# Group 0's front of three attentions: the first two projection jobs begin one row tile sooner with their casts kept together, and the last jobs' steps come between the first blocks of maxima

**Trace summary.** One profiled execution on the slowest core, in us unless ns is written; L12 is line 12 of the kernel. 1 busy time (PEld: TensorE's weight loads), 2 busy tenths in 40 slices (PEclk: granted clock), 3 DMA queues, 4 the chain that ended last, 5 costly groups with the idle time before them and its releaser, 6 DMA issues. The chain is left out here.

```text
span 2020.7 us, 33175 instructions
## 1 busy us (share of the span) xinstructions
PE 1747.2 (86%) x12196; PEld 958.3 (47%) x12196; DVE 1367.1 (68%) x2953; ACT 1054.5 (52%) x1845; POOL 243.4 (12%) x389
## 2 busy tenths in 40 slices
PE   7878989989998998987776898988999899898777
PEld 5633437534443763436462343753344376343646
DVE  6758835388883648838764883638888464883876
ACT  6443664436667443665344366443666744365544
POOL 0020220000000000235142022000000000123514
PEclk9878999979999998998887899997999999799888
DMA  7036000321100136000003700022110012700010
GB/s 229 29 110 101 2 25 22 91 59 35 34 3 1 44 86 105 2 1 1 27 27 87 124 3 6 40 69 78 38 30 7 2 44 77 114 2 1 1 31 22
DMA packets 60670, 91.59 MB, mean 45 GB/s; under 512 B 12725, under 2 KB 46565, under 8 KB 59749
## 3 DMA queue, kind: packets, MB, share of 16 engines
q1 hardware_dynamic: 60504, 89.42, 18.6%
HBM read 65.04 MB, written 23.56 MB: 44 GB/s over the span
## 5 line engine op out<-in xcount | busy, mean ns | idle before, releaser
L1545 DVE TENSOR_REDUCE mx<-ps 128x1 f32<-128x512 f32 (+4 forms) x1248 | 731.6, 643 | 137.2 <-PE ps L1319 112.2
L1523 ACT ACTIVATE probs<-ps 128x1024 f32<-128x1024 f32 (+3 forms) x640 | 492.4, 823 | 360.2 <-PE ps L1340 259.5
L1313 PE MATMUL ps<-arena_k,arena_q 61*128 61x512 bf16 (+7 forms) x1536 | 419.2, 347 | 25.0 <-DVE mx L1545 17.5
L1340 PE MATMUL ps<-arena_q,arena_k 99*128 99x512 bf16 (+7 forms) x1536 | 346.3, 333 | 26.4 <-ACT probs L1523 9.4
L1313 PEld LDWEIGHTS ps<-arena_k,arena_q 96*128 96x128 bf16 (+1 forms) x1536 | 128.0, 99 | 321.6 <-DVE mx L1545 231.9
L1373 PE MATMUL ps<-probs,v_aug 128*9 128x512 f32 (+7 forms) x2560 | 272.8, 499 | 1.6 <-ACT u_sb L1511 1.3
L1319 PE MATMUL ps<-masks 64*128 64x128 bf16 (+5 forms) x1120 | 191.0, 240 | 0.0
L1340 PEld LDWEIGHTS ps<-arena_q,arena_k 99*128 99x128 bf16 (+1 forms) x1536 | 115.5, 96 | 138.8 <-ACT probs L1523 62.7
L680 ACT ACTIVATE sd<-var 128x1 f32<-128x1 f32 x144 | 29.2, 203 | 231.1 <-DVE var L633 231.1
L1585 DVE RECIPROCAL rec<-ps 128x16 f32<-128x16 f32 x64 | 16.1, 251 | 156.4 <-PE ps L1382 156.4
L1234 POOL TENSOR_SCALAR_AFFINE_SELECT probs<-probs 128x256 f32<-128x256 f32 x160 | 64.9, 411 | 453.7 <-ACT probs L1523 452.4
(11 more groups left out here) (189 smaller groups left out, 2940.1 us busy)
## 6 DMA issues: line engine op xcount, KB each, us to landing
parts_scratch<-arena_q SPq DMA_DIRECT2D x30, 384.0 KB, 3.9
arena_q<-parts_scratch SPq DMA_DIRECT2D x72, 128.0 KB, 7.8
wL_lo<-wlo_scratch SPq DMA_DIRECT2D x4, 2144.0 KB, 7.8
parts_scratch<-attn_tok SPq DMA_DIRECT2D x12, 384.0 KB, 2.8
arena_k<-parts_scratch SPq DMA_DIRECT2D x12, 384.0 KB, 7.1
wA<-in_wA SPq DMA_DIRECT2D x3, 1024.0 KB, 7.2
arena_q<-parts_scratch SPq DMA_DIRECT2D x48, 64.0 KB, 2.7
arena_k<-parts_scratch SPq DMA_DIRECT2D x12, 256.0 KB, 8.8
```

What stands on the lines that cost most here:

```text
L1313: mm = pe.matmul(bank[:, h, :], aug_q[r0:r0 + rows1, s, t // 4, slot + h, t % 4 * P:(t % 4 + 1) * P], aug_k[r0:r0 + rows1, s, half, slot + ...
L1340: return pe.matmul(ps[:, bank + a, 0:N], aug_k[r0:r0 + rows2, s, j // 4, slot, j % 4 * P:(j % 4 + 1) * P], aug_q[r0:r0 + rows2, s, c, slot ...
L1523: act.activation(prob(i)[:, :, 0:N], ps[:, b:b + 2, 0:N], ACT.Exp, scale=scale).then_inc(exp_done, 1)
L1545: dve.tensor_reduce(mx[:, g % 2, half, t, h0:h0 + per], ps[:, bank, 0:per * n].rearrange("p (h n) -> p h n", h=per), AX, ALU.max).then_inc ...
```

**Timings so far.**

| | before |
|---|---|
| median of 3 runs | 2021.89 us |
| the profiled execution's own time | 2022.86 us |
| its span in the profile | 2020.7 us |
| mean granted TensorE clock | 0.935 |
| TensorE busy | 1747.2 us (86%) |
| VectorE busy | 1367.1 us (68%) |
| ScalarE busy | 1054.5 us (52%) |
| block maxima, line 1545, all groups | 731.6 us, 1248 operations |

**Computes.**

```python
x = x + attn_a(layernorm(x))     # A: Q, K = rope(multilora(x)); softmax(QK'/4) V; Wo
x = x + ffn(layernorm(x))        # weights looked up in a table of 16 values
x = x + attn_b(layernorm(x))     # B: scores += c_i - c_j, c = cumsum(log_sigmoid(x Wf + bf))
x = x + ffn(layernorm(x))
x = x + attn_c(layernorm(x))     # C: qkv = x W + b; softmax(QK'/4) V; W_out + b_out
x = x + tern_ffn(layernorm(x)); x = x + scan(layernorm(x)); x = x + tern_ffn(layernorm(x))
```

**Patch.** In the row tiles of the three attention segments the next stage's first work is issued from tile step 7 on instead of step 8. It no longer is the first two entries of the list of jobs but a list of its own: in B and C both jobs 0 and 1 with all remainders and casts, in A their projections, copies and rotations. The gates' scores and logarithms stand ahead of job 2. The steps of the last jobs (in B and C the projections of jobs 6 and 7 and seven remainders, in A the last rotation and five remainders) leave the list of jobs and are issued behind blocks 0, 2, 4 and 6 of group 0's maxima. In A the order of the job's banks changes from 4, 5, 0, 1 to 0, 1, 4, 5.

```diff
@@ -597,8 +597,8 @@
                         late(pe)
                     if kind != "load" and t < TILES:
                         project(t)
-                    if norms and t >= TILES:
-                        next_job(pe, t - TILES)
+                    if norms and t >= jobs_from:
+                        next_job(pe, t - jobs_from)
                     if norms and t >= lag:
                         turn(t - lag)
 
...
@@ -988,25 +988,43 @@
 
             JOBS = [(a, dt, c) for dt in range(KD) for c in range(CHUNKS) for a in range(2)]
             FIRST = len(JOBS) // KD
-            late = 1 if rope else 0
-            PE_JOBS, ACT_JOBS = [], []
-            for n in range(len(JOBS) + 2 + 2 * late):
-                PE_JOBS += [("qk", n), ("rot", n - 1), ("rest0", n - 1 - late), ("rest1", n - 2 - late)]
+            if rope:
+                PE_EARLY = [[("qk", 0)], [("qk", 1), ("rot", 0)], [("rot", 1)], []]
+                ACT_EARLY = [[("copy", 0)], [("copy", 1)], [], []]
+                PE_JOBS = [("rest0", 0), ("rest0", 1), ("qk", 2), ("rest1", 0), ("rest1", 1)]
+                ACT_JOBS = [("high", 0), ("high", 1), ("mid", 0), ("mid", 1), ("copy", 2), ("low", 0), ("low", 1)]
+            else:
+                PE_EARLY = [[("qk", 0)], [("qk", 1)], [("rest0", 0), ("rest0", 1)], [("rest1", 0), ("rest1", 1)]]
+                ACT_EARLY = [[("high", 0)], [("high", 1)], [("mid", 0), ("mid", 1)], [("low", 0), ("low", 1)]]
+                PE_JOBS, ACT_JOBS = [], []
+            SPLIT = len(JOBS) if rope else 6
+            PE_STEPS, ACT_STEPS = {}, {}
+            for n in range(3 if rope else 2, len(JOBS) + 4):
                 if rope:
-                    ACT_JOBS += [("mid", n - 3), ("low", n - 4), ("high", n - 2), ("copy", n)]
+                    pe_step = [("qk", n), ("rot", n - 1), ("rest0", n - 2), ("rest1", n - 3)]
+                    act_step = [("mid", n - 3), ("low", n - 4), ("high", n - 2), ("copy", n)]
                 else:
-                    ACT_JOBS += [("high", n), ("mid", n - 1), ("low", n - 2)]
-            PE_JOBS, ACT_JOBS = ([(what, n) for what, n in a if 0 <= n < len(JOBS)] for a in (PE_JOBS, ACT_JOBS))
+                    pe_step = [("qk", n), ("rest0", n - 1), ("rest1", n - 2)]
+                    act_step = [("high", n), ("mid", n - 1), ("low", n - 2)]
+                pe_step, act_step = ([(what, m) for what, m in a if 2 <= m < len(JOBS)] for a in (pe_step, act_step))
+                if n < SPLIT:
+                    PE_JOBS += pe_step
+                    ACT_JOBS += act_step
+                else:
+                    PE_STEPS[n], ACT_STEPS[n] = pe_step, act_step
             FIRST_C = len([b for b in PASS1 if b[0] == 0 and b[5] < 4])
             rest = [("v", t) for t in range(TILES)]
             FRONT = [rest.pop(0) for _ in range(3 if bias else 1)]
             for b in range(len(PASS1)):
                 FRONT.append(("max", b))
+                if b % 2 == 0 and SPLIT + b // 2 in PE_STEPS:
+                    FRONT.append(("step", SPLIT + b // 2))
                 if b % 2 == 1 and rest:
                     FRONT.append(rest.pop(0))
+            assert 2 * (len(JOBS) + 3 - SPLIT) < FIRST_C
 
             START = len(PASS1) + EARLY
-            job_banks, early_banks = ((4, 5, 0, 1), (2, 3)) if rope else ((2, 3, 4, 5), (0, 1))
+            job_banks, early_banks = ((0, 1, 4, 5), (2, 3)) if rope else ((2, 3, 4, 5), (0, 1))
 
             def p1_bank(i):
 
...
@@ -1273,13 +1292,40 @@
                 act.wait_ge(rem2, n + 1)
                 cast(act, n, 2)
 
-            ACT_STEPS = {"copy": copy_out, "high": cast_high, "mid": cast_mid, "low": cast_low}
-
-            def act_project(act, n):
-                what, job = ACT_JOBS[n]
-                ACT_STEPS[what](act, job)
-
-            def pe(pe, skip):
+            DO = {"copy": copy_out, "high": cast_high, "mid": cast_mid, "low": cast_low}
+
+            def rotate(pe, n):
+
+                pe.wait_ge(f_ready, n + 1)
+                if n == 2:
+                    before.wait_turned(pe, TILES)
+                if n >= 4:
+                    pe.wait_ge(cast3, n - 3)
+                pe.matmul(ps[:, job_bank(n), :], rot[:], f[:, n % 2], start=True, stop=True).then_inc(r_ready, 1)
+
+            def rest(pe, n, part):
+
+                pe.wait_ge((cast1, cast2)[part], n + 1)
+                pe.matmul(ps[:, job_bank(n), :], minus_idb[:], pt[n][:, part], start=False, stop=True,
+                          skip_group_check=True).then_inc((rem1, rem2)[part], 1)
+
+            def pe_step(pe, what, n):
+                if what == "qk":
+                    pe_project(pe, n)
+                elif what == "rot":
+                    rotate(pe, n)
+                else:
+                    rest(pe, n, 0 if what == "rest0" else 1)
+
+            def pe_early(pe, i):
+                for what, n in pl.PE_EARLY[i]:
+                    pe_step(pe, what, n)
+
+            def act_early(act, i):
+                for what, n in pl.ACT_EARLY[i]:
+                    DO[what](act, n)
+
+            def pe(pe):
 
                 n1, n_blocks, n2 = [0], [0], [0]
 
...
@@ -1429,22 +1460,18 @@
                                        start=(k == 0), stop=(k == KD - 1))
                     mm.then_inc(v_ready, 1)
 
-                for what, n in PE_JOBS[skip:]:
-                    if what == "qk":
-                        if n == 2 and gates:
-                            gate_scores()
-                        pe_project(pe, n)
-                    elif what == "rot" and rope:
-                        rotate(n)
-                    elif what == "rest0":
-                        rest(n, 0)
-                    elif what == "rest1":
-                        rest(n, 1)
-                        if n == FIRST - 1 and gates:
-                            gate_carry()
+                if gates:
+                    gate_scores()
+                for what, n in PE_JOBS:
+                    pe_step(pe, what, n)
+                    if (what, n) == ("rest1", FIRST - 1) and gates:
+                        gate_carry()
                 for what, n in FRONT:
                     if what == "v":
                         token_values(n)
+                    elif what == "step":
+                        for job in pl.PE_STEPS[n]:
+                            pe_step(pe, *job)
                     else:
                         pass1(0, n)
                 turn_max(0)
...
@@ -1494,13 +1521,16 @@
                     act.wait_ge(gact, 3)
                     act.activation(g_log, g_log, ACT.Ln, bias=1.0).then_inc(gact, 1)
 
-                for i in range(skip, len(ACT_JOBS)):
-                    act_project(act, i)
-                    if ACT_JOBS[i] == ("low", 1) and gates:
-                        gate_logs()
-                if not bias:
-                    for t in range(TILES):
-                        keep_values(t)
+                if gates:
+                    gate_logs()
+                for what, n in ACT_JOBS:
+                    DO[what](act, n)
+                for what, n in FRONT:
+                    if what == "v" and not bias:
+                        keep_values(n)
+                    elif what == "step":
+                        for kind, job in pl.ACT_STEPS[n]:
+                            DO[kind](act, job)
                 if gates:
                     act.wait_ge(gstored, 64)
 
...
@@ -1697,8 +1727,8 @@
                         r1.pe(pe, hid.pe_job)
                         for n in range(EARLY_HID, hid.n):
                             hid.pe_job(pe, n)
-                    (r2 if ffn else r1).pe(pe, lambda pe, i: att.pe_project(pe, i) if i < EARLY_JOBS else None)
-                    att.pe(pe, EARLY_JOBS)
+                    (r2 if ffn else r1).pe(pe, att.pe_early, jobs_from=JOBS_FROM)
+                    att.pe(pe)
 
                 @block.scalar
                 def _(act):
```

More of the change, by code:

```diff
@@ L548, in pool, with pe @@
                     pool.tensor_tensor(x[:, t, :], x[:, t, :], bias[i], ALU.add).then_inc(biased, 1)
-            def pe(pe, next_job=lambda pe, i: None, late=None):
+            def pe(pe, next_job=lambda pe, i: None, late=None, jobs_from=TILES):
                 def bring(t):
@@ L669, in dve, with act @@
                         keep_rest(t - lag)
-            def act(act, next_job=lambda act, i: None, late=None):
+            def act(act, next_job=lambda act, i: None, late=None, jobs_from=TILES):
                 def keep_in(t):
@@ L703, in act @@
                         root(t - 1, 1)
-                    if norms and t >= TILES:
-                        next_job(act, t - TILES)
+                    if norms and t >= jobs_from:
+                        next_job(act, t - jobs_from)
                     if norms and t >= lag:
@@ L1026, in plan @@
             pl.JOBS, pl.FIRST, pl.START, pl.p1_bank, pl.p1_before = JOBS, FIRST, START, p1_bank, p1_before
```

(11 more changed lines are left out.)

**Effect.** The kernel now needs 1.2% more time.

| | before | after |
|---|---|---|
| median | 2022.51 us | 2046.22 us (2042.89 to 2049.14, 4 runs) |
| ratio | | 1.0116, 95% interval 1.0099 to 1.0132 |
| span in the profile | 2020.7 us | 2040.8 us |
| mean granted clock of TensorE | 0.935 | 0.929 |

The kernel became slower by 1.16%, 23.7 us. The busy times hardly moved: TensorE has 1751.5 us (1747.2 before), VectorE 1367.3 us (1367.1), ScalarE 1055.4 us (1054.5). Most of the loss is waiting.

What follows compares the result with a forecast made beforehand. VectorE paces each front from the first 512-wide blocks, so the moment TensorE reaches them decides. Per row B +6.5, C +1, A -2, for two rows: +11 us on 2021.9, or 2033; likeliest 2032 us, range 2016 to 2043.

Steps and rivals of the forecast that it cites:

- B's steps behind block 0: Attention B: block 0 stays near 395, TensorE idles, two jobs and seven remainders move behind it: +6.5 us per row.
- Attention C: C's front: tail waits (1.3 us) vanish, extra cast waits push job 2 back some 3 us: about +1 us per row.
- strongest way to the other side: Block 0 starts 3 to 4 us sooner in A, C; each gains 4 us per row, B costs 2: 2010 us.
- Attention A: A's front: last rotation comes behind block 0, job 2 begins about 1.4 us later; 2 us gained per row.
- The beginning in B: Attention B: carry and gate split start about 2.5 us later, so block 0, waiting for the gates' DMA, stays near 395.

Runs made afterwards that it cites:

- The steps alone: Kernel before with the steps of the last jobs moved between the first blocks in A and C only: 2030.17 us, ratio 1.0041.
- the new beginning alone: Changed kernel with all steps of the last jobs ahead of block 0 in A, B and C, earlier start and casts kept: 2029.22 us, ratio 1.0045.

**Why the prediction was right in direction and too small.**

**The main cause, B's steps behind block 0: foreseen, sized too low.** The change made the kernel slower by 23.7 us (1.16%), and in the traces B's two fronts (from the last row tile's statistics to the end of group 0's maxima) hold 18.8 us of 20.1. TensorE can't start block 0 before the gates have come back from DRAM, 27.4 us behind the last tile's statistics before and 27.5 us after. The last two of the eight projection jobs, 6 and 7, used to run in that time; now TensorE is idle there for 8.92 us and does them later, in front of the 28 maxima that VectorE takes without a pause. With B's steps put ahead of block 0 again and the rest of the change kept, B's fronts fell from 62.9 and 63.3 us to 54.9 and 55.2 us and the kernel from 2046.2 to 2032.1 us; the steps of B moved alone, in the kernel before, made 2038.4 us of 2023.6 us. The prediction named this mechanism and put 6.5 us a row on it; it was 9.4 us. This term is the step that failed first.

**What that term left out: the price of job 6.** The moved work was reckoned as two projections of 2.1 us and seven remainders, 5.8 us, and 0.7 us for a lower clock. In the first row's timeline the moved steps add 7.8 us behind block 0. Job 6 took 3.78 us there, not about 2: TensorE had stood idle for 8.92 us, and the granted clock was 0.50, its lower level of 1.2 GHz. The 1.88 us that the prediction took for both jobs had been read from job 7. The kernel before ran job 6 at 0.50 too, in 3.65 and 3.68 us in the two rows, behind 2.04 us of idle time; there it lay ahead of block 0 and cost nothing. With B's steps moved alone, the low clock ended sooner in the first row than in the second: job 6's step kept the next block back 1.2 us less, and the front grew by 8.5 us and not 9.6 us.

**And the blocks themselves.** In B a block works on 64 of the 128 partitions, and two neighbours overlap on TensorE. A step behind every even block keeps the two of a pair apart, and the first eight blocks took 1.6 us more than before in the first row. The prediction counted only the steps' own time. With 7.8 us this makes the 9.4 us. With the steps moved behind the odd blocks B's fronts took 60.3 us in both rows, 2.7 and 3.0 us less, of which 1.7 us in the first row are the blocks.

**Attention C: the number near, the reason short.** Predicted was +1 us a row, from a later job 2 against vanished waits in the tail; measured were 0.0 and +0.4 us. Below it lie two larger effects that cancel. The steps alone cost C 6.3 and 6.8 us, since a wait of 6.42 us for the first chunk's DMA appears ahead of block 0; the new beginning alone costs 1.8 us; together, the beginning's earlier stores let block 0 start 4.9 us sooner and take the wait away, and the moved steps use up those 4.9 us behind it (4.8 us). The prediction saw an unbroken TensorE there and did not ask which DMA would come next behind it. Its strongest way to the other side had block 0 start 3 to 4 us sooner; that much happened, and C gained nothing by it.

**Attention A: the second step that failed.** Predicted was a gain of 2 us a row; the trace has -0.8 and +1.7 us, together 4.9 us worse than the forecast, nearly as much as the 5.8 us that B's term was short in its two rows. The later steps do gain 2.0 and 1.6 us by themselves. The new beginning takes it back: alone it cost 0.9 and 3.8 us. Job 2 began 2.5 and 3.1 us later against the last tile's statistics, not 1.4 us, because the remainders of jobs 0 and 1 now stand ahead of it and the first waits for its cast (2.2 us in both rows), for which ScalarE finishes the tiles first. In the second row job 2 then took 2.87 us at a granted clock of 0.62, in the first 1.88 us at 1.00, which is what parts the two fronts (59.3 and 60.7 us).

**The beginning in B: the claim holds, its ground does not.** The prediction said that the gates' chain starts 2.5 us later and that block 0 therefore stays. The gates' split in fact started at the same distance from the last tile's statistics, 17.72 us against 17.34 us: ScalarE had the logarithms done 12.3 us behind those statistics and not 15.7 us, since they now stand ahead of the casts; and the loads of chunk 0 did not come sooner either (14.84 us against 14.67 us), though the stores were issued 3.3 us sooner. The constant rows, six DMAs issued just ahead, held the stores for 7.8 us; issued behind chunk 0's loads they left a wait of 2.8 us. Then the gates' loads had to wait for the rows, and the kernel took 2051.4 us.

**The sum.** Predicted were 2 x (6.5 + 1 - 2) = +11 us and a range up to 2043 us; the fronts gave 18.8 us in B and 1.3 us in A and C together. The forecast of slower was right, the size less than half of what was measured, and 2046.2 us lies outside the range. Of the 9.1 us that the sum was short by the traces, B's term is 5.8 us and A's 4.9 us, and C's gave 1.6 us back. The rest of the measured 23.7 us, some 3.6 us, isn't in the two traces: the one of the changed kernel is of the fastest of its four executions, 2042.9 us.

**Open.** The new beginning alone gives 12.0 us in its trace and 5.6 us in its median; with the spread of single executions and two rows that differ (A +0.9 and +3.8 us), the cost is only known to be a few microseconds. No run holds the clock up with the rest unchanged, so its share is read from job 6 and job 2 at either level. Why the medians of some of these kernels lie further from the kernel before than their fronts do (8.5 us against 3.2 us with B's steps put back) isn't known. Storing and loading the gates ahead of the constant rows wasn't tried.

**What to carry to other kernels.**

Work that stands ahead of a wait may be what hides it: before it is moved behind the wait, reckon when the awaited DMA lands, also where the trace shows no wait at all, as in C, where 6.42 us came up from nothing. Move such work only together with what makes the DMA land sooner, and check that it does land sooner; here stores issued 3.3 us sooner behind 832 KB of other DMAs in the same queue brought the loads no sooner. Price moved work by its own row, at the clock that it will find, and not by that of its neighbour (3.65 us and 1.88 us here). And where the next stage is paced by another engine, put nothing into the stretch that feeds it unless that stretch has idle time of its own.

**What the runs showed that was not expected.**

- Two neighbouring groups of matmuls on partitions 0 to 63 and 64 to 127 took 0.50 us together and 0.97 us in all with full-height matmuls between them; an order of the steps that splits no pair saved 2.7 to 3.0 us a row, 1.7 us of it in the blocks.
- Six DMAs of constant rows, 832 KB, of which each goes to a few partitions, held two stores of 384 KB each for 7.8 us, though their issue takes only 2.0 us. Where one such DMA of 96 KB stood ahead of the stores, in C, the wait was 3.5 us.
- Two parts that each hurt alone in C (the steps 6.3 and 6.8 us, the beginning 1.8 us) are level together, since the earlier stores of the one end the wait that the other lays bare. In A the parts add up within 0.5 us (-2.0 + 0.9 against -0.8, -1.6 + 3.8 against +1.7), in B within 2 us (8.5 + 2.8 against 9.5, 9.6 + 1.0 against 9.2).
- The same wait of 2.2 us in A was followed by a granted clock of 1.00 in one row and 0.62 in the other.
